# A scan kernel on eight cores: softplus as one table function, a rebuilt head, and expert gates by sort and marks

## The diff under test

Softplus becomes one ACT function with its own table; POOL's part shrinks to the product `dt * xi`, and DVE's part goes, save that product for the first unit. In the head the input weights come in halves, xi's of both directions first; the first quarter of B is spread by four matmuls into PSUM, from where DVE makes the first product and a copy. The row of 2,048 indices is no longer read broadcast from DRAM: 16 matmuls spread the columns over the partitions, and DVE compares them before the first scan. The choice of the two experts uses the sorted values and `match_replace`, and the softmax comes from Exp of ACT. The add of 1 to the exponential of the importance moves from DVE to ACT.

```diff
-ACT_AT = dict(norm_x=-13, modulate=-10, gelu=-8, x0=-3, x1=-2, silu=1, dtr=3, bc=4, dt0=5, dt1=6, exp_ln=7,
-              z0=10, z1=11)
-DVE_AT = dict(stats_x=-15, conv0=-1, conv1=-1, rounded=6, log1p=10)
-POOL_AT = dict(factors_x=-12, rounding=10, softplus=13)
+ACT_AT = dict(norm_x=-13, modulate=-10, gelu=-8, x0=-3, x1=-2, silu=1, dtr=3, bc=4, dt=6, z0=10, z1=11)
+DVE_AT = dict(stats_x=-15, conv0=-1, conv1=-1)
+POOL_AT = dict(factors_x=-12, inputs=12)
...
-            sp.dma_start(in_w_sb[:, FWD], in_w[:, FWD]).then_inc(front_loaded[1], 16)
-            sp.dma_start(col_i, idx_row.broadcast_to([P, NS])).then_inc(cols_loaded, 16)
-            sp.dma_start(xproj_sb[:], xproj).then_inc(front_loaded[2], 16)
-            sp.dma_start(dt_w_sb[:], dt_w).then_inc(front_loaded[2], 16)
+            for d in (FWD, BWD):
+                sp.dma_start(in_w_sb[:, d, :, 0:DI], in_w[:, d, :, 0:DI]).then_inc(front_loaded[1 + d], 16)
+            sp.dma_start(xproj_sb[:], xproj).then_inc(front_loaded[3], 16)
+            sp.dma_start(dt_w_sb[:], dt_w).then_inc(front_loaded[4], 16)
             sp.dma_start(wmod_sb[:, :, first:], wmod[:, :, first:]).then_inc(mod_w_loaded[1], 16)
-            sp.dma_start(in_w_sb[:, BWD], in_w[:, BWD]).then_inc(front_loaded[2], 16)
+            for d in (FWD, BWD):
+                sp.dma_start(in_w_sb[:, d, :, DI:], in_w[:, d, :, DI:]).then_inc(front_loaded[5], 16)
...
-            def softplus(un, part):
-                d, i = un % 2, un - 1
-                if part == 1:
-                    pool.wait_ge(sp_rounded, i + 1)
-                    pool.tensor_tensor(u[d][:], sp_e[:], u[d][:], ALU.subtract).then_inc(sp_lost, 1)
-                else:
-                    pool.wait_ge(sp_step, 2 * (i + 1))
-                    pool.tensor_tensor(dt[d][:], u[d][:], dt[d][:], ALU.add).then_inc(dt_ready, 1)
-                    pool.wait_ge(dt_ready, i + 1)
-                    pool.wait_ge(xi_ready, 2 * un + 2)
-                    pool.tensor_tensor(u[d][:], dt[d][:], xi[d][:], ALU.mult).then_inc(u_ready, 1)
+            def inputs(un):
+                d = un % 2
+                was_read(pool, "dt1", un)
+                pool.wait_ge(xi_ready, 2 * un + 2)
+                pool.tensor_tensor(u[d][:], dt[d][:], xi[d][:], ALU.mult).then_inc(u_ready, 1)
...
                     pool.wait_ge(u_ready, un)
-                if j == 0:
-                    pool.wait_ge(b_loaded[q % 2], 16 * ((NQ * un + q) // 2 + 1))
+                if s == 1:
+                    pool.wait_ge(first_b, 1)
+                elif j == 0:
+                    pool.wait_ge(b_loaded[q % 2], 16 * ((NQ * un + q) // 2 + q % 2))
...
                 act.activation(imp_sb[:], imp_sb[:], ACT.Exp, scale=-1.0).then_inc(soft_act, 1)
+                act.wait_ge(soft_act, 2)
+                act.activation(imp_sb[:], imp_sb[:], ACT.Identity, bias=ones_col[:]).then_inc(soft_act, 1)
...
-            def take_dt(un, c):
+            def step_sizes(un, c):
                 d = un % 2
                 made(act, f"dt{c}", un)
-                if c == 0:
-                    act.wait_ge(first_u, JB)
-                    at_least(act, sp_step, 2 * (un - 1))
-                    at_least(act, u_ready, un - 2)
+                if c == 0 and un > 1:
+                    if un == 2:
+                        act.wait_ge(first_u, 2)
+                    else:
+                        act.wait_ge(u_ready, un - 2)
                 for j in range(2 * c, 2 * c + 2):
-                    act.activation(dt[d][:, j, :], halves(f"dt{c}", un)[:, j % 2, :], ACT.Relu, bias=col(d, DB + j))
-                    last = act.activation(sp_e[:, j, :], halves(f"dt{c}", un)[:, j % 2, :], ACT.Abs,
+                    last = act.activation(dt[d][:, j, :], halves(f"dt{c}", un)[:, j % 2, :], ACT.Softplus,
                                           bias=col(d, DB + j))
                 last.then_inc(bank_read_act, 1)
-            def exp_ln(un):
-                was_read(act, "dt1", un)
-                act.activation(sp_e[:], sp_e[:], ACT.Exp, scale=-1.0).then_inc(sp_made, 1)
-                act.wait_ge(sp_made, 2 * (un - 1) + 1)
-                act.activation(sp_l[:], sp_e[:], ACT.Ln, bias=1.0).then_inc(sp_made, 1)
...
-                act.activation(soft[:, 1, :], soft[:, 0, :], ACT.Exp).then_inc(gap_made, 1)
+                for t in range(TT):
+                    act.activation(odds[:, t, :], lg[:, t, 0:E], ACT.Exp, bias=top_off[:, t:t + 1])
+                    last = act.activation(odds_two[:, t, :], ranked[:, t, 0:2], ACT.Exp, bias=top_off[:, t:t + 1],
+                                          accum_out=odds_sum[:, t:t + 1])
+                last.then_inc(gap_made, 1)
...
-                    if name in ("dt0", "dt1"):
-                        take_dt(un, int(name[2]))
+                    if name == "dt":
+                        act.preload_act_table_set("softplus")
+                        step_sizes(un, 0)
+                        step_sizes(un, 1)
+                        use_exp()
...
-            act.preload_act_table_set("silu_and_others")
+            use_exp()
+            for d in (FWD, BWD):
+                last = act.activation(neg_a[:, d].rearrange("p j s -> p (j s)"), col(d, AL, JB * DS), ACT.Exp)
+            last.then_inc(neg_a_made, 1)
             begin_conv(0, 0)
             begin_conv(0, 1)
+            act.preload_act_table_set("silu_and_others")
             silu_x(0, 0)
             begin_conv(1, 0)
             silu_x(0, 1)
             begin_conv(1, 1)
-            use_exp_ln()
-            for d in (FWD, BWD):
-                last = act.activation(neg_a[:, d].rearrange("p j s -> p (j s)"), col(d, AL, JB * DS), ACT.Exp)
-            last.then_inc(neg_a_made, 1)
+            copy_bc(0)
             copy_dtr(0)
-            copy_bc(0)
+            act.preload_act_table_set("softplus")
             for c in range(2):
-                first_exp_ln(c)
...
+            def first_projections():
+                pe.wait_ge(front_loaded[3], 16)
+                bank_free(pe, "bc", 0)
+                bank_free(pe, "dtr", 0)
+                for half in range(2):
+                    pe.wait_ge(xi_ready, half + 1)
+                    for name, lo, hi in (("bc", DTR, DTR + 2 * DS), ("dtr", 0, DTR)):
+                        for j in (2 * half, 2 * half + 1):
+                            last = pe.matmul(bank(name, 0)[0:hi - lo, 0:T], xproj_sb[:, FWD, j, lo:hi],
+                                             xi[FWD][:, j, :], start=(j == 0), stop=(j == JB - 1))
+                        if half:
+                            last.then_inc(bank_made, 1)
+            def first_quarter():
+                pe.wait_ge(cols_ready, 1)
+                was_read(pe, "bc", 0)
+                for n in range(SQ):
+                    last = pe.matmul(decay_ps[:, 0, n, :], ident[0:2 * DS, n:n + 1].broadcast_to([2 * DS, P]), bc_raw[:],
+                                     start=True, stop=True)
+                last.then_inc(first_b_made, 1)
+            def spread_columns():
+                pe.wait_ge(cols_made, 1)
+                for c in range(NCH):
+                    last = pe.matmul(col_bc[:, c * P:(c + 1) * P], col_b[:, c:c + 1].broadcast_to([P, P]), ident_b[:],
+                                     start=True, stop=True)
+                last.then_inc(cols_spread, 1)
...
             turn_x(0)
+            spread_columns()
             pe.wait_ge(front_loaded[0], 16)
             input_projection(0)
             pe.wait_ge(front_loaded[1], 16)
             inner(0, 0, 0)
             inner(0, 0, 1)
-            pe.wait_ge(front_loaded[2], 16 * 3)
+            pe.wait_ge(front_loaded[2], 16)
             inner(1, 0, 0)
             inner(1, 0, 1)
-            x_projection(0, "dtr")
-            x_projection(0, "bc")
+            first_projections()
+            pe.wait_ge(front_loaded[4], 16)
...
-            def rounded(un):
-                dve.wait_ge(sp_made, 2 * (un - 1) + 1)
-                at_least(dve, w_done, STEPS * (un - 1))
-                dve.tensor_scalar(u[un % 2][:], sp_e[:], 1.0, 1.0, ALU.add, ALU.subtract).then_inc(sp_rounded, 1)
-            def log1p(un):
-                d, i = un % 2, un - 1
-                dve.wait_ge(sp_lost, i + 1)
-                dve.wait_ge(sp_made, 2 * i + 2)
-                dve.scalar_tensor_tensor(out=u[d][:], in0=sp_l[:], scalar=-LN_MARGIN, in1=u[d][:],
-                                         op0=ALU.add, op1=ALU.add).then_inc(sp_step, 1)
-                chain(dve.scalar_tensor_tensor(out=sp_e[:], in0=sp_e[:], scalar=-2.0, in1=sp_e[:],
-                                               op0=ALU.add, op1=ALU.mult))
-                dve.wait_ge(sp_step, 2 * i + 1)
-                dve.scalar_tensor_tensor(out=u[d][:], in0=sp_e[:], scalar=-0.5, in1=u[d][:],
...
-            def first_softplus(j):
-                e, l, uu, dd = sp_e[:, j, :], sp_l[:, j, :], u[0][:, j, :], dt[0][:, j, :]
```

(148 more changed lines are left out.)

92 lines of the change are left out of this document (30 added, 62 removed).

## The computation

```python
mod = (silu(c) @ wmod).reshape(16, 6, 1, 256)       # shift, scale and gate, twice
h = layernorm(x) * (1 + ca) + sa                    # x: 16 sequences x 256 tokens x 256
h = gelu(h @ w_in.T + b_in)
def mamba(x):                                       # once forward, once on the flipped sequence
    xi, z = split(x @ in_w.T)                       # 512 channels each
    xi = silu(depthwise_conv(xi, 4 taps))
    dtr, Bm, Cm = split(xi @ xproj_w.T)             # 128, 16, 16
    dt = softplus(dtr @ dt_w.T + dt_b)
    state = exp(dt * A) * state + dt * xi * B       # 512 channels x 16 states, over 256 tokens
    y = sum_states(state * C) + xi * D
    return (y * silu(z)) @ out_w.T
x = x + ga * (layernorm(fwd + flip(bwd) + h) @ w_out.T + b_out)
h = layernorm(x) * (1 + cb) + sb
logits = clip(h @ gate_w.T)                         # top 2 of 8 experts, rw = softmax of the two
weighted = (softmax(expert_atom_weights) @ atoms) * sigmoid(importance)   # 8 x 2048
out = h @ W.T + segment_sum(h[:, mask_idx % 256] * (rw @ weighted), mask_idx // 256)
x = x + gb * out
```

## Baseline

| what | value |
|---|---|
| profiled execution, its time / span of its slowest core | 408.36 / 406.6 us |
| busy: PE, DVE, ACT, POOL | 310.1, 344.2, 220.1, 287.8 us |
| scans on DVE (L1367) | 64, 2281 ns each; first at 45.71 us, last at 335.9 us |
| first unit's softplus on DVE between the first and the third scan | 47.92 to 50.83 and 54.08 to 56.97 us |
| products with C: DVE (L1380) and POOL (L584) | 39.2 and 78.8 us in sum |
| DVE from 70 to 323 us | busy 242.4 of 253 us |
| one add of 128x128 on DVE (L1554) | 6.5 us |
| four gate products of 128x16 on DVE (L1466, L1468) | 4.7 us in sum |
| column compares (L1531) in steps 42 and 43 | 3.6 us |
| PE from 323 to 348 us, from 348 to 382 us | busy 24.57 of 25, 31.76 of 34 us |

### Profiler output for the unedited kernel

How to read it: one execution, slowest core, us unless ns; L and a number is a source line. 1 busy time by engine, 2 the same in 40 slices (tenths; PEclk the granted TensorE clock), 3 DMA queues, 4 the chain that set the end, 5 groups by cost and what they waited for, 6 DMA issues and landing times.

```text
span 406.6 us, 4414 instructions; the slowest of 8 cores (400.1 to 406.6 us)
## 1 busy us (share of the span) xinstructions
PE 310.1 (76%) x1455; PEld 246.6 (61%) x1455; DVE 344.2 (85%) x399; ACT 220.1 (54%) x494; POOL 287.8 (71%) x164
## 2 busy tenths in 40 slices
PE   3759552999567667797349869969769799989995
PEld 3646421887444456685237758847648588867774
DVE  1757699878979999999999999999999997835573
ACT  4438935982467366620477963485726280644571
POOL 5100469499999879969397999998999692651054
PEclk9989765799856969689659988977789899999999
DMA  7940602913031120302020232021131100000010
GB/s 195 320 155 19 193 0 52 271 48 106 0 103 50 57 93 10 108 0 95 8 97 7 105 84 76 1 103 52 53 104 36 56 0 0 3 0 2 0 40 27
DMA packets 9441, 27.74 MB, mean 68 GB/s; under 512 B 1157, under 2 KB 3592, under 8 KB 8842
## 3 DMA queue, kind: packets, MB, share of 16 engines
q1 hardware_dynamic: 9414, 27.45, 21.3%
q10 hardware_dynamic: 4, 0.00, 0.0%
HBM read 26.79 MB, written 0.66 MB: 68 GB/s over the span
## 4 chain that ended last, share of the span: by engine, by line
DVE 39%; PE 20%; POOL 15%; issue 12%; DMA 7%; ACT 5%; SPq 1%; DVEq 0%; POOLq 0%
DVE decay_ps L1367 10%; DVE h L1367 9%; POOL h L572 9%; PE y_ps L1062 7%; DMA in_w_sb<-in_w_dram 5%; POOL h L584 4%; PE work_ps L1122 3%; PE decay_ps L1160 2%; DVE xi L1354 2%; PE work_ps L1076 2%; DVE entry_part L1483 2%; DVE sp_e L1395 2%; DVE imp_sb L1554 2%; ACT decay_ps L801 2%; DMA bc_all<-bc_scratch 1%
## 5 line engine op out<-in xcount | busy, mean ns | idle before, releaser
L572 POOL TENSOR_TENSOR h<-u,bc_all 128x1024 f32<-128x1024 f32 x64 | 154.9, 2435 | 51.6 <-DMA bc_all<-bc_scratch 37.7
L1062 PE MATMUL y_ps<-h,ident 128*128 128x256 f32 x512 | 138.8, 426 | 16.4 <-POOL h L584 9.6
L801 ACT ACTIVATE decay_ps<-dt,neg_a 128x255 f32<-128x255 f32 x256 | 106.1, 461 | 52.8 <-DVE h L1367 50.0
L1062 PEld LDWEIGHTS y_ps<-h,ident 128*128 128x128 f32 x512 | 109.9, 219 | 37.5 <-POOL h L584 10.7
L584 POOL TENSOR_TENSOR h<-h,bc_all 128x1024 f32<-128x1024 f32 x32 | 78.8, 2463 | 19.8 <-DVE h L1367 19.7
L1367 DVE TENSOR_TENSOR_SCAN decay_ps<-decay_ps,h 128x1024 f32<-128x1024 f32 x32 | 73.0, 2281 | 6.5 <-POOL h L572 5.8
L1367 DVE TENSOR_TENSOR_SCAN h<-decay_ps,h 128x1024 f32<-128x1024 f32 x32 | 73.0, 2280 | 2.0 <-POOL h L572 2.0
L1380 DVE TENSOR_TENSOR h<-decay_ps,bc_all 128x1024 f32<-128x1024 f32 x32 | 39.2, 1224 | 2.1
L1031 PE MATMUL work_ps<-xi,xproj_sb 128*128 128x256 f32 (+1 forms) x64 | 21.5, 490 | 15.2 <-ACT xi L713 15.2
L1019 PE MATMUL work_ps<-h_t,in_w_sb 128*128 128x256 f32 x112 | 27.9, 400 | 6.3 <-ACT z L721 5.2
L799 ACT ACTIVATE decay_ps<-zeros 128x4 f32<-128x4 f32 x36 | 6.2, 173 | 46.6 <-DVE h L1380 44.7
(11 more groups left out here) (196 smaller groups left out, 456.4 us busy)
## 6 DMA issues: line engine op xcount, KB each, us to landing
bc_all<-bc_scratch SPq DMA_DIRECT2D x32, 512.0 KB, 3.9
in_w_sb<-in_w_dram SPq DMA_DIRECT2D x2, 1024.0 KB, 13.9
h<-idx_row_dram SPq DMA_DIRECT2D x1, 1024.0 KB, 11.5
h<-wmod_dram SPq DMA_DIRECT2D x1, 1024.0 KB, 16.8
out_w_sb<-out_w_dram SPq DMA_DIRECT2D x1, 1024.0 KB
xproj_sb<-xproj_dram SPq DMA_DIRECT2D x1, 640.0 KB, 13.1
x_buf<-x_dram SPq DMA_DIRECT2D x2, 256.0 KB, 6.4
h<-wmod_dram SPq DMA_DIRECT2D x1, 512.0 KB, 5.9
```

Source lines behind the costliest of these rows:

```text
L572: pool.tensor_tensor(states(s), u[d][:, j:j + 1, :].broadcast_to([P, SQ, T]), b_all[:, q % 2], ALU.mult).then_inc(w_done, 1)
L801: last = act.activation(decay_ps[:, k % 2, i, lo:hi], dt[d][:, j, lo:hi], ACT.Exp, scale=neg_a[:, d, j, SQ * q + i:SQ * q + i + 1])
L1062: last = pe.matmul(y_ps[:, j, :], ident[:], states(s)[:, i, :], start=False, stop=(q == NQ - 1 and i == SQ - 1), skip_group_check=True)
```

## On the chip

Change in run time: -8.0%.

The kernel takes 377.69 us (median of 4 runs, 375.59 to 381.61) where the kernel before takes 409.19 us (median of 4): the ratio is 0.9205, with a 95% interval of 0.9157 to 0.9253. It is 31.5 us faster; 41.7 us had been forecast. One of these four runs of the kernel after, that of 381.61 us, fell into a slower state that executions of any kernel here sometimes show, and the ratios leave such runs out, so 0.9205 stands for 32.5 us. The profiled execution took 378.42 us and its slowest core, core 0, spans 376.6 us.

What follows compares the result with a forecast made beforehand. Loads were taken to bound the head, DVE the steps with POOL close behind, then PE the end. From 408.7 us, 8 us for the head and 34 of some 50 us in the steps gave 367 us, 80% range 355 to 382 us.

Steps and rivals of the forecast that it cites:

- The 34 us: From the first scan on: of some 50 us counted as taken off DVE, 34 us were forecast as gained.
- the forecast's bound on POOL: In the steps: POOL keeps some 245 us of work and becomes the bound of a stretch that took 297 us.
- DVE bounds the steps, and loses 27.6 us of softplus passes: Steps: DVE loses four passes per unit for three units, 27.6 us, and 2 us of waits.
- The first unit's softplus between its first scans, 5.8 us: Between the first unit's scans: DVE loses 5.8 us of softplus, part of the some 50 us.
- POOL loses two passes a unit and becomes the bound: Steps: POOL loses two passes per unit, about 15 us, keeps some 245 us of work and becomes the bound.
- The add on DVE, up to 6.5 us: Steps: DVE loses up to 6.5 us of the add, part of the some 50 us.
- The column compares in steps 42 and 43, 3.6 us: Steps: DVE loses 3.6 us of column compares, which move ahead of the convolutions in the head.
- The gate arithmetic, about 5 us: Steps: DVE loses about 5 us of gate arithmetic; taking work off the last gates gives little, PE being nearly full.
- The head, 8 us: Before the first scan: shorter waits for loads, then DVE's convolutions bind; first scan near 38 us, 8 us earlier.
- Table loads delay decays by a few us: Steps: two table loads and four Softplus in one step of each unit delay decays by a few us.

## Afterwards

### Why the prediction was right in direction and range, and 10 us too hopeful

The change is worth 31.5 us (409.19 to 377.69 us, ratio 0.9205, interval 0.9157 to 0.9253). The forecast was 367 us with a range of 355 to 382 us. The main cause is the softplus taken off DVE and POOL: with the table softplus and the new choice of experts alone, in the old head, the kernel takes 384.9 us, so about 25 of the 31.5 us come without the head, and 1.6 to 2.5 us of these are the choice's.

By the starts of the scans on the median core, the head gave 4.5 us where 8 us had been forecast, and the stretch from the first scan to the last 24.5 us (287.2 to 262.8 us) where 34 us had been forecast; the rest of the gain comes behind the last scan. The 34 us were a choice out of 50 us and not worked out: the forecast's bound on POOL, 245 us of work in a stretch of 297 us, would have let all 50 us through.

- *DVE bounds the steps, and loses 27.6 us of softplus passes.* Right, and the larger part of the gain: the scans gain 10.8 us between steps 10 and 11 and 14.5 us between steps 26 and 28, where the passes of the second and third unit stood. With four dummy passes a unit back on DVE, 27.8 us of its time, the finished kernel takes 389.2 us, 11.5 us more (11.3 +- 3.5 us by the ratios). Under half of DVE's time was kernel time.
- *The first unit's softplus between its first scans, 5.8 us.* This term failed. By the scan of step 4 2.4 us of it had been gained, but from the first scan to that of step 10 the kernel took 43.8 us before and 45.0 us after. In its place came 12.9 us of waits for decays on the slowest core, behind the loads of Silu's, Softplus's and Gelu's tables and ACT's own wait for projections, and on POOL a wait of 7.8 to 8.8 us for the third quarter of B from DRAM (3.7 to 6.0 us in the kernel before). Which of them counts most was not tried.
- *POOL loses two passes a unit and becomes the bound.* The first half is right: with two dummy passes a unit back on POOL, 11.4 us, it takes 383.7 us, 6.0 us more. The second half fell. In the kernel after POOL waits 18.4 us for PE or for B and 16.0 us for scans, and DVE waits 19.6 us for ACT and 15.2 us for PE. The bound goes from engine to engine, and each engine's time is repaid by two fifths to a half (with the error of the ratios, by a quarter to a half on DVE and by a quarter to four fifths on POOL). The dummy passes sum to 17.5 us of the 25. The rest of the 25 was not isolated beyond the choice's part: both engines' passes at once, their waits for each other and for ACT, and ACT's own Abs, Exp and Ln, none of which the dummies have.
- *The add on DVE, up to 6.5 us.* This term failed. Nearly all of the record's 6.5 us was a wait behind POOL, not the add. With the add gone, the next such instruction, a scale of 64 elements, takes 6.32 us; with only the add put back it takes 0.24 us again, the add 6.51 us, and the kernel 375.7 us, no slower. From the scan of step 18 to that of step 19 there were 9.2 us before and 10.8 us after.
- *The column compares in steps 42 and 43, 3.6 us.* This term failed as well: from the scan of step 42 to that of step 44 the kernel took 18.4 us before and 16.6 us after, softplus and compares together. PE makes the join of the first sequence there; DVE's wait for it, 1.0 us over the whole run before, grew to 10.0 us, 9.0 us of it here. It had been hidden, in turn, by the third unit's softplus and by the compares: with softplus gone and the compares kept, the first compare's record grew from 2.84 to 9.10 us, behind POOL, and the two steps took 17.0 us. Letting the statistics of the join come one step later only moved the wait (377.3 us).
- *The gate arithmetic, about 5 us.* Half of it came: from the scan of step 52, behind which the choice begins, to that of step 63 the kernel took 47.6 us before and 45.1 us after. Between the scans of steps 53 and 63 there was next to nothing (38.5 to 38.1 us); as the prediction said of late steps, PE is nearly full there (24.6 of 25 us busy in the kernel before, from 323 to 348 us). What the second sequence's choice, behind the last step, gave was not isolated.
- *The head, 8 us.* The mechanism was right and the size too large: the transfers of the input weights and of B are off the chain, and the first scan starts 4.5 us earlier on the median core, at 40.0 us, not at 38 us. The forecast stopped at the convolutions; behind them stand the projections, B's spreading on PE and two passes of DVE that read it from PSUM, before the first decays may be written there. On the slowest core the granted clock was 0.66 between 26 and 33 us, and the first projections took 6.16 us; on core 7, at 0.94, they took 4.42 us, and its first scan starts at 39.6 us. Head, moved compares and add together are worth the 7.2 us between 384.9 and 377.7 us, 6.8 +- 3.3 us by the ratios; at the last scan of the median core 3.0 us of it show.
- *Table loads delay decays by a few us.* Right: without seven of the loads around the step sizes, and with Relu for Softplus, it takes 372.3 us, 5.0 +- 3.4 us less by the ratios. Each load is 1.28 us in the trace. The Trainium skill, "ScalarE: Activation LUTs", section "What ACT_TABLE_LOAD costs", gives about 1283 ns for one, and the trace agrees.

The step that failed, in one sentence: of some 50 us counted as taken off DVE, 34 us were forecast as gained, with POOL as the next bound, and 24.5 us came, as waits for POOL, ACT and PE that this work had covered took its place.

### What to carry to other kernels

When several engines are each busy for most of a pipelined stretch, an engine's busy time is not its price. Between 70 and 323 us of the kernel after, DVE, POOL and PE are each busy for about 85% of the time; there 27.8 us of DVE cost 11.5 us and 11.4 us of POOL 6.0 us. Before counting a removed instruction whole, look at what its engine would meet next, an instruction of another engine that isn't done yet, and at how long its shortest record is: a tiny instruction with a record of several microseconds holds a wait, and with that instruction gone the wait can fall on the next one, as it did here from the add to the scale and from the softplus passes to the compare.

### What the runs showed of the hardware

A DVE TENSOR_SCALAR that reads and writes SBUF waited through three POOL passes issued back to back, 6.3 to 6.5 us, and ended within 0.1 us of the last of them, in the kernel after and with the add put back alike. With the table softplus in the old head, a compare of 128x2048 waited through four, 9.1 us on every core, where the one after it, with POOL idle, took 0.72 us. But this is no rule for the kind of instruction: in the kernel before the same compare got in behind one POOL pass, after 2.84 us.

Chained DVE passes (SCALAR_TENSOR_TENSOR with both inputs in SBUF) did get their turn: put back on DVE alone, they took 2.65 us each in the mean while POOL's passes beside them grew, as this time line of POOL in that kernel shows.

```profile
84.56 4.70 POOL L564 TENSOR_TENSOR h<-u,bc_all 128x1024 f32<-128x1024 f32 x2
89.20 3.35 POOL L576 TENSOR_TENSOR h<-h,bc_all 128x1024 f32<-128x1024 f32 x1
92.51 3.33 POOL L545 TENSOR_TENSOR u<-dt,xi 128x1024 f32<-128x1024 f32 x1
95.80 3.32 POOL L564 TENSOR_TENSOR h<-u,bc_all 128x1024 f32<-128x1024 f32 x1
```

From 2.35 us to 3.3 us each: the cost of sharing fell on both engines. When a DVE instruction has to wait for a gap between POOL's and when it gets in was not tried.
